# Keys of two heads side by side in the one-pass matmul type, y turned once and doubled, bias rows in three bf16 parts

## The chip, the cores and the metric

One core of a Trainium2 chip runs the whole program. The metric is the device time of one execution in microseconds (us). Five engines work side by side: TensorE (PE in the profile, with its weight loads as PEld), VectorE (DVE), ScalarE (ACT), GpSimd (POOL) and SyncE (SP, which issues DMAs). They meet at semaphores only.

## The reference

64 sequences of 128 tokens, model width 64, go through one layer of a small language model:

- **Token part.** An embedding of the token plus a sum over neighbour embeddings weighted by a 128x128 distance matrix; a linear map, LayerNorm with scale and shift, SiLU, a linear map `w2` with bias `b2`. The result is h.
- **Attention part.** y = LayerNorm(h). Eight heads of width 32 with query, key and value weights and biases. Query i sees the odd keys j < i and itself. softmax, weighted sum of values, output map `W_O` with bias `b_O`; the result is added to h.
- **Expert part.** A second LayerNorm, a gate with softmax that picks two of 16 experts for every token, and the weighted sum of the two experts' outputs SiLU(x w1) * (x w2) w3, added to h.

All of it is float32.

## The kernel before, in words

Tokens of a sequence lie on the 128 partitions, even ones first, odd ones behind. Four batches (sequences) make a **group**; there are 16 groups. The main loop (`body` on each engine) makes 16 passes. In pass g, group g does its softmax and its attention, group g+1 its token part and the first half of its attention (y, keys, diagonal, values), and group g-1 its gate and the sending of its rows to the experts' sorted buffer. After the passes the experts' stage runs over the sorted rows (36 steps of four tiles), and a last stage adds the picked rows and stores. The order on each engine is written out by hand; an engine executes its list strictly in order, and each step begins with waits on semaphores.

The steps that the change and the prediction touch, all of the group that comes next unless said otherwise:

- `y_norm` (DVE, line 1383) makes `y_tok`, the normalized h with a 1 in the last column. `att_y` (PE, 640) turns it, two batches at a time, into bank `ps_g0`; `att_yt` (ACT, 1071) copies it to `y_t`. `split_y` (DVE, 1391 and 1394) cuts y into a high part (upper bits) and a rest beside each other, `turn_parts` (PE, 667) turns these four 128x128 blocks into bank `ps_g1`, and ACT (1075) copies them to `parts_t` in the one-pass float type fp32r. `turn_parts` waits until DVE's `slots` (1546) has read the other numbers that lie in `ps_g1`.
- `keys` (PE, 575, the line of a helper that issues most matmuls): y times the product of key and query weights, per head. The weights `a_bd` hold a head's 64x64 matrix twice on the diagonal, so that one plain-float32 matmul of 128 columns does a head for the two batches of each pair. Eight such matmuls, four to each of the banks `ps_g0` and `ps_g1`; ACT (1080) copies each bank to `g_sb`.
- `even_qk` and `values` (PE, 575) take `parts_t` with high and low weights in the one-pass type; `products` (DVE, 1400) and ACT's copies (1086, 1093 to 1099) follow.
- `scores` (PE, 575): the mask, in bf16 through an identity, and then `y_t` against `g_sb`: 64 rows, 512 columns, one matmul for each batch of a pair. DVE takes the row maxima (1418) and subtracts them (1428).
- `attend` (PE, 575): probabilities times values into `ps_z`. `turn_z` (PE, 770) turns the normalized result, ACT (1118) copies it to `zt`, and `project_out` (PE, 575) multiplies by `W_O`. For each of its two batches a matmul of `ones_row` with `bo_rows` comes first: the bias in two rows (a cut one and its rest), 128 columns in the one-pass type. `tok_w2` begins with the same for `b2`, 512 columns.
- `add_attention` (DVE, 1464) adds the output, for the group of the pass. Behind its first call stands `slots` (1546 to 1554), which computes where the rows of the group before go; POOL's `send` (530) issues eight indirect DMAs with them.

A pass of PE ends: `project_out(g,0)`, `att_y`, `turn_parts`, `attend(g,2)`, `attend(g,3)`, `keys` twice, `even_qk` twice, `values 0`, `turn_z(g,1)`, `values 1`, `project_out(g,1)`, `values 2` and `3`, `diagonal`.

## Time and profile before

| | us |
|---|---|
| median of 3 runs | 1122.56 (1120.24 to 1131.3) |
| the profiled execution | 1121.56 |
| its span, first to last instruction | 1119.7 |
| PE busy | 809.8 (72% of the span) |
| DVE, ACT, POOL busy | 404.2, 353.1, 408.1 |
| mean granted TensorE clock | 0.746 of full speed |

The span is what the trace covers; 1.9 us of the execution lie around it. Busy times of engines overlap. The granted clock is 1.00 at 2.4 GHz and 0.50 at 1.2 GHz, so a mean of 0.746 says that about half of the span ran at half speed.

### The profile page before, as it was taken

How to read it: one execution, taken by the hardware profiler on the slowest of the kernel's cores; microseconds unless marked ns; L12 is line 12 of the kernel's file. 1: busy time of each engine (PE TensorE's matmuls, PEld its weight loads, DVE VectorE, ACT ScalarE, POOL GpSimd, SP SyncE). 2: the span in 40 equal slices, each digit the busy share in tenths (PEclk: the TensorE clock that was granted, in tenths of full speed). 3: DMA queues.
4: the chain of work that ended last, by engine and by line, in shares of the span. 5: the costliest groups of instructions: out<-in, count | busy, mean ns of one | idle time of the engine just before them, and what ended most of it. 6: DMA issues, size and time to landing. Idle time of an engine off the chain costs nothing.

```text
span 1119.7 us, 15915 instructions
## 1 busy us (share of the span) xinstructions
PE 809.8 (72%) x4184; PEld 609.9 (54%) x4201; DVE 404.2 (36%) x1029; ACT 353.1 (32%) x854; POOL 408.1 (36%) x536
## 2 busy tenths in 40 slices
PE   4787788888787888788887788887156555666650
PEld 3565565655566556565665556555045545556540
DVE  4435425254452635425354352532311111111113
ACT  2543424334333333424334333331022222222210
POOL 6304152232513225142241523124324454554560
PEclk9988858868868788758888868685577686666765
DMA  7401010100101001010100100000222222222007
GB/s 128 96 1 29 10 38 0 38 19 19 38 0 38 19 19 31 7 38 6 32 24 14 38 0 19 0 19 17 68 63 59 58 53 58 57 52 59 24 23 229
DMA packets 72776, 43.12 MB, mean 39 GB/s; under 512 B 30962, under 2 KB 65778, under 8 KB 72754
## 3 DMA queue, kind: packets, MB, share of 16 engines
q1 hardware_dynamic: 61844, 28.91, 10.7%
q0 software_dynamic: 8704, 13.26, 3.8%
q10 hardware_dynamic: 2206, 0.68, 0.2%
q8 instruction: 11, 0.18, 0.1%
q14 instruction: 11, 0.09, 0.0%
HBM read 25.35 MB, written 17.47 MB: 38 GB/s over the span
## 4 chain that ended last, share of the span: by engine, by line
PE 54%; another core or an unknown queue 15%; DVE 10%; issue 9%; ACT 7%; SPq 2%; DMA 2%; POOL 1%; DVEq 0%; ACTq 0%; POOLq 0%
PE ps_z L575 21%; PE bank L575 17%; PE ps_scores L575 8%; PE bank L748 4%; DVE row_max L1418 3%; DVE probs L1428 2%; ACT probs_t L1112 2%; ACT zt L1118 1%; PE bank L770 1%; PE bank L667 1%; POOL expert_out L565 1%; DMA ew_high<-expert_out 1%; ACT probs L1228 1%; PE bank L936 1%
## 5 line engine op out<-in xcount | busy, mean ns | idle before, releaser
L565 POOL DMA_INDIRECT expert_out<-y_rows,ends x144 | 138.3, 960 | 151.6 <-DVE y_rows L1664 102.9
L530 POOL DMA_INDIRECT sorted_rows<-rows,slot_u x128 | 125.3, 979 | 135.6 <-issue 112.4
L497 POOL COPY picked_before<-picked_all 128x16 bf16<-128x16 bf16 x16 | 8.5, 530 | 364.3 <-DVE picked L1515 364.3
L575 PE MATMUL bank<-ew_sb,probs 128*128 x288 | 57.9, 362 | 69.7 <-ACT probs L1228 65.2
L575 PEld LDWEIGHTS ps_z<-v_odd,probs_t 128*128 128x128 f32 x512 | 94.3, 275 | 21.2 <-issue 16.4
L575 PE MATMUL ps_z<-v_odd,probs_t 128*128 128x66 f32 x512 | 100.7, 363 | 0.7 <-DVE resid L1464 0.7
L575 PEld LDWEIGHTS bank<-ew_sb,probs 128*128 128x128 f32 x288 | 51.9, 265 | 80.7 <-issue 80.4
L1112 ACT ACTIVATE probs_t<-bank 128x512 f32<-128x512 f32 x64 | 37.9, 592 | 119.2 <-PE bank L748 117.4
L748 PE MATMUL bank<-ident,probs 128*128 128x128 f32 x256 | 51.7, 337 | 22.1 <-ACT zt L1118 12.5
L916 PE MATMUL bank<-ident,pads 128*128 128x128 f32 x144 | 30.6, 352 | 43.9 <-issue 22.3
L575 PE MATMUL ps_z<-pv_even,ident 64*64 64x264 f32 x128 | 61.2, 571 | 0.0
L575 PE MATMUL ps_z<-wo_sb,zt 128*128 128x128 f32 x256 | 60.3, 373 | 0.0
L1664 DVE TENSOR_TENSOR y_rows<-bank,ends 128x256 f32<-128x256 f32 x36 | 15.3, 425 | 120.8 <-PE bank L575 84.8
L748 PEld LDWEIGHTS bank<-ident,probs 128*128 128x128 f32 x256 | 37.6, 177 | 34.7 <-issue 33.3
L1418 DVE TENSOR_REDUCE row_max<-ps_scores 128x16 f32<-128x1024 f32 x32 | 39.2, 1225 | 39.2 <-PE ps_scores L575 39.2
L916 PEld LDWEIGHTS bank<-ident,pads 128*128 128x128 f32 x144 | 23.2, 188 | 48.8 <-issue 48.8
L575 PE MATMUL bank<-qkv_high,parts_t 128*128 128x256 f32 (+1 forms) x128 | 39.8, 337 | 13.1 <-DVE qk_prod L1400 10.1
L575 PEld LDWEIGHTS ps_z<-wo_sb,zt 128*128 128x128 f32 x256 | 45.1, 250 | 5.8
L1464 DVE TENSOR_TENSOR resid<-ps_z,resid 128x256 f32 (+1 forms) x32 | 13.6, 425 | 93.7 <-PE ps_z L575 93.7
L575 PE MATMUL ps_scores<-g_sb,y_t 64*128 64x512 f32 x128 | 45.6, 796 | 0.0
L575 PEld LDWEIGHTS bank<-y_t,a_bd 128*128 128x128 f32 x256 | 39.6, 244 | 7.9 <-issue 7.9
L575 PE MATMUL bank<-y_t,a_bd 128*128 128x128 f32 x256 | 43.0, 337 | 0.0
(253 smaller groups left out, 1697.7 us busy)
## 6 DMA issues: line engine op xcount, KB each, us to landing
pads<-sorted_rows SPq DMA_DIRECT2D x144, 65.0 KB
rel_sb<-_fside_BSS_rel_dist_dram SPq DMA_DIRECT2D x32, 128.0 KB, 2.6
ids_sb<-in_x_dram SPq DMA_DIRECT2D x16, 200.0 KB
expert_out<-y_rows,ends POOLq DMA_INDIRECT x144
ew<-in_L_ffn_w_dram SPq DMA_DIRECT2D x4, 512.0 KB, 8.7
sorted_rows<-rows,slot_u POOLq DMA_INDIRECT x128
ew<-expert_out SPq DMA_DIRECT2D x4, 512.0 KB
ew_high<-expert_out SPq DMA_DIRECT2D x4, 512.0 KB
```

Source lines behind the costliest of these rows:

```text
L530: pool.indirect_dma_start(sorted_rows, bass.IndirectOffsetOnAxis(ap=slot_u[:, k, b:b + 1], axis=0), rows[:, k, b, :], None).then_inc(rows_ ...
L565: pool.indirect_dma_start(expert_out, bass.IndirectOffsetOnAxis(ap=ends[:, q, u, 1:2].bitcast(U32), axis=0), y_rows[:, q, u, :], None).the ...
L575: return pe.matmul(out, lhsT, rhs, start=start, stop=stop, skip_group_check=True)
L667: last = pe.transpose(ps_g1[:, b * P:(b + 1) * P], y_parts[:, b, :, :].rearrange("p i f -> p (i f)"), ident[:])
L748: last = pe.transpose(ps_pt[:, j * P:(j + 1) * P], probs[:, p, par, j * P:(j + 1) * P], ident[:])
L770: last = pe.transpose(ps_pt[:, (2 * par + c) * P:(2 * par + c + 1) * P], zn[:, par * H + 4 * c:par * H + 4 * c + 4, :], ident[:])
L916: last = pe.transpose(ps_g0[:, u * P:(u + 1) * P], x_rows[:, q, u, 0:2 * D], ident[:])
L1112: act.activation(probs_t[:, b % 2, :, :].rearrange("p j t -> p (j t)"), ps_pt[:], ACT.Copy)\
L1418: dve.tensor_reduce(row_max[:, p, :], s, AXX, ALU.max).then_inc(max_step[p], 1)
L1428: dve.tensor_tensor(probs[:, p, :, :].rearrange("p c (h k) -> p (c h) k", h=H), s, bc(row_max[:, p, :], HALF), ALU.subtract).then_inc(sub_ ...
L1464: dve.tensor_tensor(r, ps_z[:, :, 3 * P:4 * P], r, ALU.add).then_inc(h2_ready[p], 1)
L1664: dve.tensor_tensor(y_rows[:, q, :, :], bank, ends[:, q, :, 0:1].broadcast_to([P, 4, D]), ALU.mult).then_inc(o_ready[q % 2], 1)
```

## The change

`keys` no longer uses the block-diagonal float32 weights. The product of key and query weights of two heads (r and r+4) stands side by side in 128 columns, its 64 rows twice one below the other, and is split into `a_high` and `a_low`, both in the one-pass type. The moving operand is `parts_t` (high part of y on rows 0 to 63, rest on rows 64 to 127), for four batches at once: 256 columns. Eight matmuls as before.

y is turned once: `y_norm` writes it twice side by side, four transposes (`turn_y`) bring both copies to `ps_g1`, ACT copies them into the one-pass type (`high_parts`) and again in full (`whole_y`), and DVE subtracts on the lower 64 rows, so that `parts_t` holds high part and rest. `att_y`, the bit cut and the rest before the transposes go away. `scores` now goes by batch and by pair of heads: four matmuls of 256 columns in place of two of 512. The bias rows become three rows of bf16 at partitions 0, 32 and 64, with `ones_row` in bf16 too. On DVE `split_y` stands behind `add_attention(g,0)` and `slots`, in the prologue `qkv_parts` and the new `key_parts` stand ahead of it.

```diff
-        y_tok = sb("y_tok", [P, GB, D])
-        y_parts = sb("y_parts", [P, GB, 2, D])
+        y_tok = sb("y_tok", [P, GB, 2, D])
-        y_t = sb("y_t", [P, NP, P])
-        g_sb = sb("g_sb", [P, H, NP, HALF])
+        y_t = sb("y_t", [P, GB, P])
+        g_sb = sb("g_sb", [P, 4, GB, HALF])
...
-            step(pool.memset(a_bd[:], 0.0))
...
-            def att_y(g):
+            def turn_y(g):
                 wait(pe, y_ready, g + 1)
-                pair_transposes(ps_g0, y_tok).then_inc(y_psum, 1)
-            def turn_parts(g):
-                wait(pe, y_split, g + 1)
                 wait(pe, v_ready[3], g)
                 wait(pe, slot_ready, g - 1)
                 for b in range(GB):
...
             def keys(g, i):
-                wait(pe, yt_ready, g + 1)
-                if i == 1:
-                    wait(pe, parts_ready, g + 1)
-                for h in range(4):
-                    last = mm(ps_g[i][:, h * P:(h + 1) * P], a_bd[:, 4 * i + h, :], y_t[:, :, HALF:P],
-                              start=(h == 0))
+                wait(pe, parts_ready, g + 1)
+                if i == 0:
+                    wait(pe, gz_ready, g + 1)
+                for r in (2 * i, 2 * i + 1):
+                    for w in (a_high, a_low):
+                        last = mm(ps_g[i][:, r % 2 * 2 * P:(r % 2 + 1) * 2 * P], w[:, r, :].bitcast(F32R),
+                                  parts_t[:, :, HALF:P].bitcast(F32R), start=(r == 2 * i and w is a_high))
...
+                for c in range(2):
+                    mm(ps_scores[:, c, :], ident_b[:], causal[:], stop=False)
                 for par in range(2):
-                    mm(ps_scores[:, par, :], ident_b[:], causal[:], stop=False)
-                for par in range(2):
-                    at = slice(par * D, (par + 1) * D)
-                    last = mm(ps_scores[:, par, :], y_t[at, p, 0:P], g_sb[at, :, p, :], start=False)
+                    b = 2 * p + par
+                    for c in range(2):
+                        at = slice(c * D, (c + 1) * D)
+                        last = mm(ps_scores[:, c, par * 2 * P:(par + 1) * 2 * P], y_t[at, b, :], g_sb[at, :, b, :],
+                                  start=False)
...
-                    mm(out, ones_row[0:33, :].bitcast(F32R), bo_rows[0:33, :, :].rearrange("p i f -> p (i f)").bitcast(F32R),
-                       stop=False)
+                    mm(out, ones_row[0:65, :], bo_rows[0:65, :, :].rearrange("p i f -> p (i f)"), stop=False)
...
+            def high_parts(g):
+                wait(act, parts_psum, g + 1)
+                wait(act, v_psum[1], 2 * g)
+                wait(act, qk_psum[1], g)
+                act.activation(parts_t[:].rearrange("p b t -> p (b t)").bitcast(F32R), ps_g1[:], ACT.Copy)\
+                   .then_inc(y_high, 1)
+            def whole_y(g):
+                wait(act, parts_psum, g + 1)
                 wait(act, s_psum[1], g)
+                act.activation(y_t[:].rearrange("p b t -> p (b t)"), ps_g1[:], ACT.Copy).then_inc(yt_ready, 1)
...
+            def key_parts():
+                dve.wait_ge(act_const, 1)
+                for r, bank in enumerate((ps_z[:, 0, :], ps_z[:, 1, :], ps_g1, ps_pt)):
+                    ins = dve.tensor_tensor(a_low[:, r, :].bitcast(F32R), bank[:, 0:2 * D], a_high[:, r, :], ALU.subtract)
+                step(ins)
...
             def split_y(g):
+                wait(dve, y_high, g + 1)
+                wait(dve, yt_ready, g + 1)
+                low = parts_t[D:2 * D, :, :]
+                dve.tensor_tensor(low.bitcast(F32R), y_t[D:2 * D, :, :], low, ALU.subtract).then_inc(parts_ready, 1)
...
             h_stats(0)
+            qkv_parts()
             y_norm(0)
+            key_parts()
             split_y(0)
-            qkv_parts()
             out_weights()
```

## Rows read from the trace of the kernel before

**Rows 1.** The page: busy us, share of the span, instructions.

```profile
PE 809.8 (72%) x4184; PEld 609.9 (54%) x4201; DVE 404.2 (36%) x1029; ACT 353.1 (32%) x854; POOL 408.1 (36%) x536
```

**Rows 2.** Windows, four passes: us, busy us by engine (instructions), clock, DMA.

```profile
123.00:171.00 48.00, 41.97 (x190) 29.79 (x189) 20.80 (x52) 16.06 (x41) 16.01 (x21) 0.68 0.07 22
...
458.00:505.00 47.00, 41.05 (x185) 29.27 (x185) 20.32 (x51) 15.76 (x39) 16.00 (x21) 0.67 0.08 23
505.00:553.00 48.00, 38.67 (x228) 28.70 (x229) 21.32 (x54) 19.91 (x53) 15.94 (x21) 0.83 0.07 22
...
695.00:744.00 49.00, 43.49 (x186) 31.20 (x187) 20.73 (x53) 15.69 (x39) 11.68 (x17) 0.63 0.03 11
```

**Rows 3.** Chain of waits, 362 to 603 us: start us, us, what.

```profile
457.67 2.67 PE ps_scores L575 x5
...
553.36 2.67 PE ps_scores L575 x5
```

**Rows 4.** Timeline, first kind of pass, its end: start us, us, engine, line, operation.

```profile
449.27 0.96 POOL L530 DMA_INDIRECT sorted_rows<-rows,slot_u  x1 [0.30 <-issue]
450.36 0.60 ACT L1118 ACTIVATE zt<-bank 128x512 f32<-128x512 f32 x1 [3.24 <-remote]
...
451.01 0.44 PE L575 MATMUL ps_z<-bo_rows,ones_row 33*128 33x128 f32 x1 [2.76 <-ACT zt L1118]
...
451.37 1.23 PE L575 MATMUL ps_z<-wo_sb,zt 128*128 128x128 f32 x4
```

**Rows 5.** Timeline, PE alone, the same pass: output bias, keys, even keys and queries.

```profile
436.05 0.32 PE L575 MATMUL ps_z<-bo_rows,ones_row 33*128 33x128 f32 x1
436.31 0.71 PE L575 MATMUL ps_z<-wo_sb,zt 128*128 128x128 f32 x4
...
442.38 2.05 PE L575 MATMUL bank<-y_t,a_bd 128*128 128x128 f32 x16
444.23 0.39 PE L575 MATMUL bank<-parts_t,qkv_high 128*128 128x256 f32 x1
...
444.69 0.28 PE L575 MATMUL bank<-parts_t,qkv_low 128*128 128x256 f32 x1
```

**Rows 6.** Timeline, PE alone, second kind of pass: the same, and short bf16 matmuls.

```profile
495.29 3.74 PE L575 MATMUL bank<-y_t,a_bd 128*128 128x128 f32 x16
...
508.16 0.84 PE L575 MATMUL bank<-table_b,one_hot 100*128 100x128 bf16 x12
```

**Rows 7.** Timeline, POOL and ACT of that pass: its last send, its copy of zt.

```profile
499.18 0.96 POOL L530 DMA_INDIRECT sorted_rows<-rows,slot_u  x1 [0.30 <-issue]
...
502.12 0.60 ACT L1118 ACTIVATE zt<-bank 128x512 f32<-128x512 f32 x1 [0.20 <-PE bank L770]
```

**Rows 8.** Timeline, first kind of pass: from y to the keys.

```profile
436.88 0.42 DVE L1383 TENSOR_TENSOR y_tok<-resid,rs_b 128x252 f32<-128x252 f32 x1 [0.80 <-ACT rs_b L1053]
...
438.07 0.42 DVE L1464 TENSOR_TENSOR resid<-ps_z,resid 128x256 f32 x1
...
438.77 0.63 PE L667 MATMUL bank<-ident,y_parts 128*128 128x128 f32 x4 [0.65 <-DVE slot L1546]
...
440.30 1.08 POOL L530 DMA_INDIRECT sorted_rows<-rows,slot_u  x1 [5.47 <-issue]
```

**Rows 9.** Timeline, the first scores of that pass: loads and matmuls.

```profile
410.53 0.51 PEld L575 LDWEIGHTS ps_scores<-g_sb,y_t 64*128 64x128 f32 x4 [0.84 <-issue]
410.54 2.08 PE L575 MATMUL ps_scores<-g_sb,y_t 64*128 64x512 f32 x4
```

**Rows 10.** Groups by line: xcount, busy us, mean ns, idle before.

```profile
L1441 DVE TENSOR_TENSOR pv_even<-v_even,p_diag 64x528 f32<-64x528 f32 x32 | 22.1, 692 | 0.6 <-ACT p_diag L1107 0.6
```

**Rows 11.** Timeline of the prologue: POOL fills a_bd, DVE splits weights.

```profile
10.69 0.95 POOL L442 MEMSET a_bd<- 128x1024 f32 x1
...
27.56 1.08 DVE L1346 COPY qkv_w<-ps_scores 128x256 f32<-128x256 f32 x3
...
30.73 0.29 DVE L1313 TENSOR_REDUCE wo_mean<-wo_sb 128x2 f32<-128x128 f32 x1
```

More of the change, by code:

```diff
@@ L204, in lm_tower_kernel @@
         hidden_t = probs[:, 0, :, :].rearrange("p c (v f) -> p c v f", v=4)
-        hidden = g_sb[:].rearrange("p (i u) c k -> p i u (c k)", i=2)
+        hidden = g_sb[:].rearrange("p (i r) (e b) k -> p i (r e) (b k)", i=2, e=2)
         y_rows = sb("y_rows", [P, QB, 4, D])
@@ L244, in lm_tower_kernel @@
         diag_psum, diag_ready = sem("diag_psum"), sem("diag_ready")
-        v_psum = sem("v_psum")
+        v_psum = [sem(f"v_psum{par}") for par in range(2)]
         v_ready = [sem(f"v_ready{b}") for b in range(GB)]
@@ L256, in lm_tower_kernel @@
                 "z_step", "zn_ready", "zt_psum", "zt_ready", "wo_psum", "h2_ready"))
-        y2_split, y_cut, y_split, parts_psum, parts_ready = (sem(n) for n in (
-            "y2_split", "y_cut", "y_split", "parts_psum", "parts_ready"))
+        y2_split, y_high, parts_psum, parts_ready = (sem(n) for n in (
+            "y2_split", "y_high", "parts_psum", "parts_ready"))
         y2_ready, y2_psum, y2t_ready, gate_psum, pick_step, gap_ready, ex_ready = (sem(n) for n in (
@@ L328, in _ @@
             load(wo_sb[:, :, 0, :], W_O.rearrange("(c h) d m -> (h d) c m", c=2))
-            for i in (0, 32):
+            for i in (0, 32, 64):
                 load(bo_raw[i:i + 1, 0, :], row(b_O))
@@ L435, in _ @@
             step(pool.memset(eps_col[:], EPS))
-            step(pool.memset(y_tok[:, :, D - 1:D], 1.0))
+            step(pool.memset(y_tok[:, :, :, D - 1:D], 1.0))
             assert n == TOK_AT, n
@@ L747, in turn_probs @@
                 for j in range(4):
-                    last = pe.transpose(ps_pt[:, j * P:(j + 1) * P], probs[:, p, par, j * P:(j + 1) * P], ident[:])
+                    c, at = j // 2, (2 * par + j % 2) * P
+                    last = pe.transpose(ps_pt[:, j * P:(j + 1) * P], probs[:, p, c, at:at + P], ident[:])
                 last.then_inc(pt_psum, 1)
@@ L817, in _ @@
             key_query()
-            att_y(0)
-            pe.wait_ge(act_const, 1)
-            turn_parts(0)
+            pe.wait_ge(dve_const, KEY_AT)
+            turn_y(0)
             keys(0, 0)
             keys(0, 1)
-            pe.wait_ge(dve_const, QKV_AT)
             even_qk(0, 0)
@@ L863, in body @@
                 if there(g, 1):
-                    att_y(g + 1)
-                    turn_parts(g + 1)
+                    turn_y(g + 1)
                 attend(g, 2)
@@ L996, in _ @@
                 load_tok(w2_bd[i * D:(i + 1) * D, i, 0, :], w2)
-                load_tok(b2_raw[32 * i:32 * i + 1, 0, :], row(b2))
+            for i in (0, 32, 64):
+                load_tok(b2_raw[i:i + 1, 0, :], row(b2))
             act.add_instruction(mybir.InstLoadActFuncSet(
@@ L1006, in key_query @@
                 for r, bank in enumerate((ps_z[:, 0, :], ps_z[:, 1, :], ps_g1, ps_pt)):
-                    for i in range(2):
-                        at = slice(i * D, (i + 1) * D)
-                        last = act.activation(a_bd[at, r::4, i * D:(i + 1) * D],
-                                              bank[at, 0:2 * D].rearrange("p (c f) -> p c f", c=2), ACT.Copy)
+                    last = act.activation(a_high[:, r, :].bitcast(F32R), bank[:, 0:2 * D], ACT.Copy)
                 last.then_inc(act_const, 1)
@@ L1090, in values @@
                 bank = ps_g[b % 2]
-                wait(act, v_psum, g * GB + b + 1)
+                wait(act, v_psum[b % 2], 2 * g + b // 2 + 1)
                 wait(act, z_done[b], g)
@@ L1291, in table_weights, with cut_row @@
                 assert n == FILM_AT
+            def cut_row(rows, raw):
+                step(dve.tensor_copy(rows[:], raw[:]))
+                for at in (slice(32, HALF), slice(HALF, 96)):
+                    ins = dve.tensor_tensor(raw[at, :, :], raw[at, :, :], rows[at, :, :], ALU.subtract)
+                step(ins)
+                for at in (slice(32, HALF), slice(HALF, 96)):
+                    ins = dve.tensor_copy(rows[at, :, :], raw[at, :, :])
+                step(ins)
+                at = slice(HALF, 96)
+                step(dve.tensor_tensor(raw[at, :, :], raw[at, :, :], rows[at, :, :], ALU.subtract))
+                step(dve.tensor_copy(rows[at, :, :], raw[at, :, :]))
             def tok_weights():
@@ L1411, in score_views, with by_bank @@
                 return (ps_scores[:].rearrange("p c (h k) -> p (c h) k", h=H),
-                        diag_s[:, 2 * p:2 * p + 2, :].rearrange("p b h -> p (b h)"))
+                        diag_s[:, 2 * p:2 * p + 2, :].rearrange("p b (c r) -> p c b r", c=2))
+            def by_bank(row):
+                return row.rearrange("p (c b r) -> p c b r", c=2, b=2)
             def row_maxima(g, p):
@@ L1602, in body @@
                     y_norm(g + 1)
-                    split_y(g + 1)
                 add_attention(g, 0)
@@ L1606, in body @@
                     slots(g - 1)
+                if there(g, 1):
+                    split_y(g + 1)
                 denominators(g, 1)
```

87 lines of the change are left out of this document (35 added, 52 removed).

## The prediction

> **What bounds the kernel now.** The page first: PE is busy 72% of the span and no other engine above 36% [rows 1], so an edit that takes work off PE looks like time. Busy shares mix stages, so I went to windows of single passes, then to the chain of waits, then to the timeline of one pass.
>
> The windows show two kinds of pass. In the one from 458 to 505 us the clock was 0.67 and PE was busy 41.05 us; in the next it was 0.83 and PE was busy 38.67 us [rows 2]. From first scores to first scores these two took 553.36 - 457.67 = 95.69 us, 47.85 each [rows 3], so a clock well up hardly shortens them. Something else than PE's speed closes the first kind (fast clock, 12 of 16 passes); the second kind is at 0.63 to 0.68, 4 passes, the first and the last of them shown [rows 2].
>
> The timeline shows it. At the end of a first-kind pass ACT's copy of zt sat idle 3.24 us and began at 450.36, right behind the last of POOL's eight sends (449.27 + 0.96 = 450.23), and PE idled 2.76 us for it [rows 4]. No wait in the code joins the two: zt waits for PE's transposes, which had been issued by then. The trace doesn't say who holds it back, but the end of the sends is where it comes free. The sends begin at 440.30, after `slots`, after `add_attention(g,0)` at 438.07 [rows 8], after `project_out(g,0)`. So the loop that closes a first-kind pass is: output projection, its addition on DVE, slots, eight sends (10 us), zt, the other projection, values, scores. PE's work between the sends' start and their end is **covered**, and the keys lie there (442.38 to 444.43 [rows 5]). In the second kind PE runs at half speed over the keys (3.74 us [rows 6]), the last send ends at 499.18 + 0.96 = 500.14, and zt comes 2 us later, at 502.12, with 0.20 us of idle [rows 7]. There PE's own work closes the pass.
>
> **The change part by part**, per pass.
>
> *Output bias.* Four matmuls of 128 columns leave the one-pass type for bf16. Now one takes 0.26 us at full clock until the next matmul starts (436.05 to 436.31 [rows 5]) and 0.36 at half (451.01 to 451.37 [rows 4]). The nearest bf16 row, twelve of 128 columns, gives 0.84 / 12 = 0.07 at full clock [rows 6], so some 0.13 at half. That is -0.2 each at full and -0.23 to -0.3 at half. Both projections lie on the loop, two biases each: in a first-kind pass -0.4 in front of the sends and -0.5 behind zt; in a second-kind pass the clocks change places. **-0.9 in either.** For `b2` columns and passes over them stay as they are: 0, at most -0.2.
>
> *Keys.* Eight matmuls of 256 one-pass columns for eight float32 ones of 128, which stand in the trace as 16. The shape exists already: the first set of `even_qk` has its fourth start 0.46 us behind its first [rows 5], 0.15 a step, so eight make 1.2. Keys take 1.85 now (442.38 to 444.23), so -0.6 at full clock; at half, by 3.74 / 2.05, -1.2, and at most -1.7 if half the columns is half the time. First kind: **0, covered by the sends**; were the cover gone, -0.6. Second kind: on the path.
>
> *y.* Two of six transposes go: of 0.63 for four [rows 8], 0.3 at full, 0.6 at half. `turn_y` still waits for `slots`, so in the first kind nothing is won there. What is new is a chain in series behind it: ACT copies 128x512 twice (0.60 each, the size of zt's copy [rows 4], 0.2 more than the 256-wide copy it replaces, estimated by width), DVE subtracts 64x512 (at most 0.69, the row for 64x528 [rows 10]), then the keys, which now wait for `parts_ready` from the first one on. 439.40 + 1.2 + 0.7 + 0.2 of hops = 441.5. PE is in `attend(g,2)` and `(g,3)` until 442.38 [rows 5], so it is hidden with 0.9 us to spare. Queued behind the subtraction on DVE stand `denominators(g,1)`, which need that attend anyway; queued behind the longer copies on ACT is the fourth copy of probabilities, for which `attend(g,3)` waits: up to 0.2 later, also under the sends. On DVE y_norm grows from 0.42 to about 0.7 and the two split steps no longer stand ahead of `add_attention`, so slots is not held back by DVE and the 0.4 of the bias arrives at the sends. POOL and SP run the same list in the passes.
>
> *Scores.* Eight issued matmuls of 256 columns where four of 512 stand, for each of two calls. The four last 2.08 us together at half clock, 1.04 for two [rows 9]. A record of the keys, 128 columns, takes 3.74 / 16 = 0.234 at half [rows 6], so 512 columns take 0.94, and 1.04 fits two at once (64 rows each) with 0.1 to spare for a pair. Columns stay the same; the pairs double. Below: 0, half the columns take half the time. Above: two more pairs per call pay that 0.1, or 0.05 at full clock, in two calls: +0.3 a pass. I take +0.3, because the keys' records are the nearest to matmuls this short. By the Trainium skill ("TensorE: Matmul & The Clock Gate", Part 3, on what overlaps) a weight load runs beside a matmul only when the row groups differ; then the later loads of a call lie open, and two such pairs of loads come in with the change: the sum would be 1123 (worked out under the rivals). The trace differs: all four loads are done 0.51 us after the first began, while the first two matmuls run on [rows 9]; the sum goes by the row.
>
> *Prologue.* DVE's weight split (27.56 to 30.73 [rows 11]) moves ahead of y_norm, and four subtractions follow; `out_weights` (now from 30.73) and its longer bias cut come behind `split_y`. y_norm started at 26.3, so y and everything behind it start some 3 us later; keys are then shorter by 1.2, and POOL's 0.95 fill of a_bd goes. **+1.5**, between 0 and +3. The two extra loads of bias rows hide under waits for larger ones.
>
> *Sum.* First kind: -0.9 + 0.3 = -0.6, and 12 passes make -7. Second kind: in front of zt PE loses 0.5 (bias), 0.6 (transposes), 1.2 (keys), but zt can't come before the sends' end, 500.14 - 0.5 = 499.6, which caps it at -2.5; with -0.4 behind zt and +0.3 that is -2.4. I count half, -1.2, for the clock of this pass rises only around the end of the keys (3.74 us, then 0.28 a matmul as in the fast pass), and shorter keys may let it rise later. 4 passes make -5. -7 - 5 + 1.5 = -10.5. The profiled execution took 1121.56 us (span 1119.7 and 1.9 around it), 1.0 under the median. 1121.56 - 10.5 = **1111**; with the ends above (scores and prologue 0, second kind whole: -0.9 x 12 - 2.7 x 4 = -22; second kind nothing, prologue +3: -4) 1100 to 1118. Of the PE work removed by these steps, 14 for the bias, 12 for the keys and 6 for the transposes, two thirds would not show.
>
> **Rivals.**
>
> *Absorbed.* The two kinds of pass last equally long at clocks of 0.67 and 0.83, as if what is won before a clock change were given back after it. Then only the prologue shows: 1123. For it: rows 2 and 3. Against: the loop named above has no slack where the bias stands.
>
> *The wait at zt goes.* If less dense PE work ends the late release, the 2.76 us idle goes in 12 passes, 33 us, and perhaps the half-speed stretch behind it: 1111 - 33 = 1078. Against: it ended with the sends, and those stay.
>
> *Scores lose their pairs.* Now two run at once. If eight run one behind another, each with half the columns of one now, a call takes twice as long: +2.1 at half and some +1.05 at full clock, both ahead of the row maxima, which wait for them. 3.15 x 16 = 50, less the 0.3 already in: 1111 + 50 - 5 = 1156. It decides at the pairs' start times: any call with pairs starting together refutes it. Against: two row halves alternate as now.
>
> *Loads of scores lie open.* Four loads take 0.51 at half clock [rows 9], 0.25 for a pair, 0.13 at full. If the shorter matmuls no longer cover them, two more pairs per call make 0.5 + 0.26 = +0.76 a pass: 1111 + 12 = 1123. Rows 9, where loads run under matmuls, speak against it. The Trainium skill's rule cited above would make it so in every kernel.
>
> *Less dense work, lower clock.* Every pass becomes the second kind for longer, with PE at half for so much longer that each loses 2 us: +32, 1143. For it: the kinds differ by the clock alone, so small shifts decide. Against: passes at 0.67 weren't longer.
>
> **How the numbers follow.** Chances: the sum 0.45 (0.26 of it under 1111.3, 0.19 above), absorbed 0.22, wait at zt gone 0.13, pairs lost 0.07, loads open 0.06, lower clock 0.07. About 1% is what a measurement of this kernel tells from no change. Faster: 0.26 + 0.13 = 0.39, and 0.03 from absorbed passes that keep a part = 0.42. Within 1%: 0.19 + 0.19 + 0.06 = 0.44. Slower: 0.14. The predicted time is the sum's. The range takes in the sum's ends, absorbed and open loads and half of the case without the wait, and leaves out the two slow ones: 1084 to 1130.
>
> **What would show it.** Keys: eight matmuls, about 1.2 us at full clock. Output bias: 0.07 to the next matmul. Sends starting 0.4 earlier against the end of the pass's first scores; zt still at the last send's end. Scores: pairs at equal starts, 2.1 to 2.4 us at half. First scores of the first pass 1.5 later than now. Wrong, if zt's idle is gone, if PE waits for `parts_ready`, or if passes are still 47.8 apart.

## The result, and the profile after

The changed kernel takes **1094.25 us** (median of ten runs, 1076.07 to 1102.5) where the kernel before took 1122.88 beside it: ratio **0.965, 95% interval 0.958 to 0.973**. The forecast was 1111 us; 1094 lies inside its range, but the gain is 28.6 us where the sum had 10.5. The ratios in this document leave out runs over 1.5% longer than the fastest of the same kernel, so they differ from those of the medians (here 0.975); for one kernel (e10) too few were left, and there the ratio is that of the medians.

The profiled execution took 1098.91 us, 22.65 less than that of before. From first row maxima to first row maxima (DVE, the operation that begins a pass in this account), with the rows of DVE that bound it:

```profile
41.70 1.23 DVE L1418 TENSOR_REDUCE row_max<-ps_scores 128x16 f32<-128x1024 f32 x1 [1.42 <-PE ps_scores L575]
...
80.81 1.23 DVE L1418 TENSOR_REDUCE row_max<-ps_scores 128x16 f32<-128x1024 f32 x1 [0.39 <-PE ps_scores L575]
...
747.11 1.23 DVE L1418 TENSOR_REDUCE row_max<-ps_scores 128x16 f32<-128x1024 f32 x1 [0.48 <-PE ps_scores L575]
```

Above the kernel before, below the changed one: the timeline's start, duration, engine, line, operation, and in brackets the idle time ahead of it.

```profile
45.77 1.22 DVE L1430 TENSOR_REDUCE row_max<-ps_scores 128x16 f32<-128x1024 f32 x1 [2.80 <-PE ps_scores L572]
...
81.87 1.23 DVE L1430 TENSOR_REDUCE row_max<-ps_scores 128x16 f32<-128x1024 f32 x1 [0.65 <-PE ps_scores L572]
...
728.72 1.23 DVE L1430 TENSOR_REDUCE row_max<-ps_scores 128x16 f32<-128x1024 f32 x1 [2.32 <-PE ps_scores L572]
```

So the prologue is 45.77 - 41.70 = 4.07 us **longer**, the first pass 36.10 instead of 39.11 (-3.0), the fourteen passes behind it 646.85 instead of 666.30 (**-19.45**, from 47.6 to 46.2 each), and what follows the last first row maxima, experts and all, 4.3 shorter (span 1096.9 to 1119.6). The page's line of busy times, against [rows 1], would say that PE lost 17.5 us:

```profile
PE 792.3 (72%) x4152; PEld 622.0 (57%) x4169; DVE 409.5 (37%) x1025; ACT 352.7 (32%) x850; POOL 406.6 (37%) x535
```

What matters is in the windows. For each stretch: its length, busy time of PE, PEld, DVE, ACT, POOL (instructions), granted clock, DMA share, GB/s. First the kernel before, one pass of each kind of [rows 2], each with its **tail**, the stretch from the second copy of zt to the next row maxima:

```profile
508.28:556.05 47.77, 38.27 (x207) 27.41 (x207) 20.90 (x54) 17.86 (x46) 15.94 (x21) 0.79 0.07 22
546.02:556.05 10.03, 9.05 (x41) 6.46 (x43) 1.03 (x4) 4.39 (x14) 0.00 (x0) 0.53 0.02 7
460.36:508.28 47.92, 41.81 (x207) 30.65 (x208) 20.99 (x54) 17.82 (x46) 16.00 (x21) 0.71 0.08 22
502.12:508.28 6.16, 5.69 (x45) 4.24 (x47) 1.29 (x5) 4.29 (x14) 0.00 (x0) 1.00 0.00 0
```

The first kind has the sends at full clock and then a tail at half; the second has half clock through the sends and a tail at full. That is why both last the same: they pay the half clock in different places. The changed kernel, three passes in a row, then their tails:

```profile
497.04:544.53 47.49, 38.07 (x205) 29.18 (x205) 21.04 (x52) 17.86 (x46) 15.91 (x21) 0.72 0.08 22
544.53:590.10 45.57, 38.80 (x205) 29.81 (x206) 21.18 (x52) 17.87 (x46) 15.97 (x21) 0.69 0.08 23
590.10:633.72 43.62, 34.38 (x205) 25.86 (x205) 21.04 (x53) 17.89 (x46) 15.90 (x21) 0.81 0.08 24
535.36:544.53 9.17, 8.19 (x45) 6.67 (x47) 1.03 (x3) 4.27 (x14) 0.00 (x0) 0.50 0.00 0
584.48:590.10 5.62, 4.78 (x45) 3.90 (x47) 1.03 (x3) 4.27 (x14) 0.00 (x0) 1.00 0.00 0
625.44:633.72 8.28, 7.29 (x45) 5.74 (x47) 1.03 (x4) 4.37 (x14) 1.05 (x2) 0.61 0.05 16
```

The last of the three is of the first kind (43.62), the middle one of the second (45.57), and the first is of a **third kind** that the profile of before has nowhere: half clock through most of the sends and again in the tail (47.49; the granted clock is 0.69 from the first send to zt and 0.50 in the tail). The fourteen passes are three of the first kind (43.6 to 45.2 us), six near the second (45.4 to 46.4) and five of the third (47.4 to 49.6); the kernel before had nine and four, and one at 44.98. Cut at four starts of the trace (row maxima, first output bias, first send, second zt), in us:

| pass | front | bias to sends | sends to zt | tail | sum |
|---|---|---|---|---|---|
| before, first kind, at 508.28 | 23.42 | 4.25 | 10.07 | 10.03 | 47.77 |
| after, first kind, at 590.10 | 23.05 | 3.74 | 8.56 | 8.27 | 43.62 |
| before, second kind, at 460.36 | 24.22 | 5.57 | 11.97 | 6.16 | 47.92 |
| after, second kind, at 544.53 | 23.72 | 4.74 | 11.50 | 5.62 | 45.58 |
| after, third kind, at 497.04 | 23.13 | 3.73 | 11.45 | 9.17 | 47.48 |

Like for like a pass gained 4.1 us (first kind) or 2.3 (second), not 0.6 and 1.2. Had all fourteen gained that, 14 x 2.3 to 4.1 = 33 to 58 us would show; 19.45 do, mostly because the third kind gives 2 to 4 us back in five of them.

### The profile page after: what moved, and what is told of

It reads as the page before. It is cut to its first block, busy times and chain, and to the rows that moved or that the text cites. A ratio compares the mean times of both kernels' runs of the same rounds, so it can differ in the third digit from the quotient of the medians.

```text
span 1097.0 us, 15818 instructions
## 1 busy us (share of the span) xinstructions
PE 792.3 (72%) x4152; PEld 622.0 (57%) x4169; DVE 409.5 (37%) x1025; ACT 352.7 (32%) x850; POOL 406.6 (37%) x535
## 4 chain that ended last, share of the span: by engine, by line
PE 45%; issue 21%; SPq 14%; DVE 10%; ACT 6%; another core or an unknown queue 2%; DMA 1%; DVEq 0%; POOL 0%; ACTq 0%; POOLq 0%
PE ps_z L572 18%; PE bank L572 14%; SPq L366 8%; PE ps_scores L572 6%; PE bank L747 5%; DVE row_max L1430 3%; SPq L361 3%; ACT probs_t L1107 2%; PE bank L769 2%; DVE probs L1441 2%; ACT zt L1113 1%; PE bank L661 1%; DMA ew_high<-expert_out 1%; SPq L277 1%
## 5 line engine op out<-in xcount | busy, mean ns | idle before, releaser
L572 PEld LDWEIGHTS ps_z<-v_odd,probs_t 128*128 128x128 f32 x512 | 100.4, 291 | 24.6 <-issue 17.0
L572 PE MATMUL ps_z<-v_odd,probs_t 128*128 128x66 f32 x512 | 106.9, 380 | 3.0 <-ACT probs_t L1107 2.1
L747 PE MATMUL bank<-ident,probs 128*128 128x128 f32 x256 | 56.4, 361 | 21.5 <-ACT zt L1113 12.4
L572 PE MATMUL ps_z<-pv_even,ident 64*64 64x264 f32 x128 | 65.2, 605 | 0.0
L911 PE MATMUL bank<-ident,pads 128*128 128x128 f32 x144 | 33.5, 378 | 42.3 <-DMA pads<-sorted_rows 21.1
L747 PEld LDWEIGHTS bank<-ident,probs 128*128 128x128 f32 x256 | 41.1, 190 | 35.2 <-issue 33.8
L572 PE MATMUL ps_z<-wo_sb,zt 128*128 128x128 f32 x256 | 54.0, 361 | 0.0
L572 PE MATMUL ps_scores<-g_sb,y_t 64*128 64x256 f32 x256 | 44.8, 478 | 0.0
L1441 DVE TENSOR_TENSOR probs<-ps_scores,row_max 128x1024 f32<-128x1024 f32 x32 | 39.2, 1225 | 3.7
L1230 ACT ACTIVATE probs_t<-ps_z 128x512 f32<-128x512 f32 x18 | 10.7, 597 | 90.9 <-remote 66.8
```

The costliest lines, as they stand in the source:

```text
L572: return pe.matmul(out, lhsT, rhs, start=start, stop=stop, skip_group_check=True)
L747: last = pe.transpose(ps_pt[:, j * P:(j + 1) * P], probs[:, p, c, at:at + P], ident[:])
L911: last = pe.transpose(ps_g0[:, u * P:(u + 1) * P], x_rows[:, q, u, 0:2 * D], ident[:])
L1441: dve.tensor_tensor(probs[:, p, :, :].rearrange("p c (h k) -> p (c h) k", h=H), s, bc(row_max[:, p, :], HALF), ALU.subtract).then_inc(sub_ ...
```

## The experiments

**Each part alone.** e1 is the kernel before with the bias edits only, e2 the changed kernel without them.

```diff
 e1  -mm(out, ones_row[0:33, :].bitcast(F32R), bo_rows[0:33, ...].bitcast(F32R), stop=False)
     +mm(out, ones_row[0:65, :], bo_rows[0:65, ...], stop=False)        # likewise b2; keys, y, scores as before
 e2  the reverse of it in the changed kernel
```

e1: 

> The kernel before with the bias rows in three bf16 parts; keys, y and scores as before. Theory A (zt comes free when PE's queued semaphore increments get through late in the sends; the shorter keys let some of them pass sooner, and the bias only adds its 0.9 us a pass): -0.9 x 16 = -14 us and about +1 in the prologue, ratio to before 0.988; zt still about 0.1 us behind the end of the sends where the clock is full. Theory B (the bias made the whole gain, as it lies twice on the loop): ratio 0.965 to 0.975. Theory C (PE's summed work is the bound, each us taken from it shows): 14 of 32 us removed, so 0.44 of the gain, ratio 0.985.

e2: 

> The changed kernel with the old two-row float32r bias; keys of two heads, one turn of y and scores by 256 columns as in the change. Theory A: zt is released a step (1.44 us) sooner in full-clock passes and keys save 1.2 us in the half-clock ones: 16 x -1.3 = -21 us and +3 in the prologue, ratio to before 0.984. Theory B: nothing from the keys, ratio 1.00. My forecast's step (keys covered by the sends, 0 in twelve passes): -5 + 1.5 us, ratio 0.997. Theory C: 18 of 32 us removed, 0.56 of the gain, ratio 0.98.

Measured: e1 **0.979** (0.971 to 0.986), e2 **1.009** (1.004 to 1.013). The bias alone gave more than the forecast's 0.988, and the keys alone nothing. So the times lie nearest to theory B's, and theory C falls with e2. But e2's trace has what theory A said: in its four passes with the clock full at the sends, zt came 2.1 to 2.9 us *ahead* of the end of the last send. Here is one, the turning of zt on PE, its copy on ACT, and POOL's last sends:

```profile
454.52 0.61 PE L771 MATMUL bank<-ident,zn 128*128 128x128 f32 x4
...
455.61 0.60 ACT L1115 ACTIVATE zt<-bank 128x512 f32<-128x512 f32 x1 [1.58 <-PE bank L771]
...
456.25 0.96 POOL L529 DMA_INDIRECT sorted_rows<-rows,slot_u  x1 [0.30 <-issue]
...
457.52 0.95 POOL L529 DMA_INDIRECT sorted_rows<-rows,slot_u  x1 [0.30 <-issue]
```

zt starts at 455.61, the last send ends at 457.52 + 0.95 = 458.47. Theory A fails in e1, though: with the old keys, zt is 0.8 to 1.4 us ahead in six of e1's nine such passes, where it had zt behind. In e2's profiled execution the fourteen passes are 10.7 us shorter than before's; the prologue (+3.5), the first pass (+4.1) and the stretch behind the passes (+3.4) took it back.

**Is zt released by the count of PE's increments?** e3 and e4 put one more into PE's queue ahead of the one that zt waits for, and take one away.

```diff
 e3  +first = both_parts(...) of values(0);  +if b == 0: first.then_inc(spare, 1)
 e4  -values(0)'s .then_inc(v_psum[0], 1)   # ACT's order already implies it
```

e3: 

> The changed kernel; the first matmul group of values(0) increments a semaphore that nobody waits for, so one more PE increment stands in the queue ahead of the one that zt waits for. No matmul is added. Theory A: zt one step of 1.44 us later wherever ACT waits for it, 16 x 0.7 to 1.44 = +11 to +23 us over the changed kernel, ratio to before 0.975 to 0.986. Theories B and C, and the rival that zt is tied to the end of the sends by itself: as the changed kernel, 0.965.

e4: 

> The changed kernel; values(0) of the passes no longer increments its own semaphore (ACT, which had waited for it, has already waited for zt's transposes behind it in PE's order). So one PE increment fewer stands ahead of zt's. Theory A: zt one step of 1.44 us sooner where it waits on the queue, 16 x 0.7 to 1.44 us, ratio to before 0.945 to 0.955. Theories B and C, and the rival that zt is tied to the end of the sends by itself: as the changed kernel, 0.965.

Measured: e3 **0.957** (0.950 to 0.964), e4 **0.965** (0.959 to 0.971). One more isn't slower and one fewer isn't faster; in both, zt comes 2.1 to 2.9 us ahead of the end of the sends in full-clock passes. The theory's count falls.

**Does the clock set the time of a pass?** PE idles behind `values(1)` for zt, and in the front for the gate's operand. Both idle stretches are filled with matmuls that nobody reads, in either kernel.

```diff
 e5 (before), e6 (after)
   +wait(pe, resid_set, g + 2)
   +for _ in range(10): mm(ps_tok[:], ident_b[:], causal[:])     # ahead of project_out(g, 1)
 e7 (before), e8 (after): also
   +keep_streaming(g, 7)                                         # ahead of gate(g - 1)
```

e5: 

> The kernel before with ten matmuls (bf16, 512 columns, into a bank that nobody reads) on PE between values(1) and the second output projection, where PE idles 2 to 3.4 us for zt. Theory D (a pass's time is set by where the clock is half; in the kernel before the idle at zt is followed by a tail from zt to the next row maxima of 10.03 us at half clock in 10 of 14 passes, against 6.17 at full): the tails come down to 6.2, 10 x 3.8 = -38 us, less some 10 us for passes in which PE didn't idle there, ratio to before 0.965 to 0.98. Theory E (the half-clock tail is not due to the idle): 1.00 to 1.01, since the added matmuls fill idle time or delay the projection.

e6: 

> The changed kernel with the same ten matmuls in the same place. Theory D: tails of 8.3 to 9.7 us at half clock in 8 of 14 passes come down to 5.6, 8 x 3.5 = -28 us, less 10, ratio to before 0.94 to 0.955; against the filled kernel before (e5) the change is then worth only what its work is: -0.9 us a pass for the bias and +4 in the prologue, 0.985 to 0.995. Theory E: 0.965 to 0.975.

e7: 

> As e5, and seven more such matmuls ahead of the gate's in the front of the pass, where PE idles 1.86 us and the clock is half for 10.2 us behind it. Theory D: the front (row maxima to the first output projection) goes from 23.4 us to 20 to 21.5, 14 x 2 to 3 = -28 to -42 us beyond e5, ratio to before 0.93 to 0.95. Theory E: as e5 or slower.

e8: 

> The changed kernel with both fillings. Theory D: front 23.1 us to 20 to 21.5, 28 to 42 us beyond e6, ratio to before 0.905 to 0.93, and 0.985 to 0.995 of e7. Theory E: as e6 or slower.

Measured: e5 **1.034** (1.024 to 1.043), e6 **0.934** (0.926 to 0.941), e7 **0.952** (0.945 to 0.958), e8 **0.909** (0.903 to 0.915; 1010.3 us). Windows of a pass and its tail, e5, then the same of e6, then two whole passes, e7 and e8:

```profile
333.78:384.23 50.45, 44.81 (x218) 32.17 (x217) 20.90 (x54) 17.78 (x46) 15.98 (x21) 0.70 0.07 21
375.88:384.23 8.35, 8.03 (x56) 5.13 (x57) 1.30 (x5) 4.26 (x14) 0.00 (x0) 1.00 0.00 0
```

```profile
380.44:421.42 40.98, 33.67 (x211) 24.59 (x209) 21.02 (x54) 17.94 (x46) 15.95 (x21) 0.88 0.09 26
414.97:421.42 6.45, 6.09 (x53) 4.37 (x51) 1.02 (x4) 4.40 (x14) 1.84 (x2) 1.00 0.09 31
```

```profile
353.10:393.32 40.22, 33.56 (x225) 23.18 (x224) 21.04 (x54) 17.80 (x46) 16.22 (x21) 1.00 0.09 26
```

```profile
485.97:523.71 37.74, 31.09 (x219) 21.99 (x217) 21.05 (x54) 17.81 (x46) 16.47 (x21) 1.00 0.09 28
```

In all four the tails of the fourteen passes are at full clock, as theory D said, but for one of 0.91 in e7 and one of 0.90 in e8. But e5's expectation fell: with its tails at full clock, 13 of 14 passes of the kernel before went into the second kind, with half clock from the front through the sends. There PE hadn't idled for zt, so the ten matmuls lie on the path: the tail is 8.35 where it had been 6.16. The changed kernel with the same filling settled in the first kind instead, twelve passes near 41 us. With the front filled too, the mean front falls from 23.5 us, in either kernel, to 19.8 (e7) and 19.7 (e8).

e7 and e8 also give the change its price without the clock: two passes wholly at 1.00, 40.22 and 37.74, are 2.48 apart (front 0.10, bias to sends 0.66, sends to zt 1.45, tail 0.27). The others wholly at 1.00 take 39.65 to 40.99 us in e7 and 37.70 to 38.21 in e8. So theory D's other forecast, that the change takes only 0.5 to 1.5% from a kernel filled alike, missed: by medians e8 is 0.955 of e7.

**The parts with the clock held up.** e9 and e10 are e1 and e2 with both fillings.

e9: 

> The bias edit alone (e1) with both fillings, so that the clock is mostly full. Theory F (at full clock each part shows its own worth: the bias -0.4 us ahead of the sends and -0.4 to -0.5 behind zt): 15 x -0.85 = -13 us against the filled kernel before, ratio to before 0.935 to 0.945 where that one had 0.952; zt 0 to 0.7 us ahead of the end of the sends as there. Theory G (the parts only shift the pattern of the clock): anything between 0.91 and 0.955, with half-clock time a pass (5.6 us in e7, 7.3 in e8) moving with it.

e10: 

> Keys, y and scores of the change without the bias (e2), with both fillings. Theory F: sends 0.3 us sooner (DVE's split no longer ahead of the addition) and zt 1.4 to 2.8 us ahead of the end of the sends where it was 0 to 0.7, so -1.3 us a pass, -20 in all, +4 in the prologue: ratio to before 0.935 to 0.945. My forecast's step (keys covered by the sends): 0.955, no better than the filled kernel before. Theory G: anything between 0.91 and 0.96.

Measured: e9 **0.925** (0.917 to 0.933), e10 0.946 (medians). By medians the filled kernels stand at 0.956 with neither part, 0.927 with the bias, 0.946 with the keys, 0.912 with both: the bias takes 2.9%, the keys 1.0%, the product of the two would be 0.918. Unfilled, by medians too, the bias gives 0.986, the keys 1.009, both 0.975: the product would be 0.995. So the whole times about add in the filled kernels and don't in the others. But the filled ones ran on two chips, e10's six runs lie between 1047 and 1092 us, and e9 and e10 still have half clock at the sends in ten of fourteen passes. The bias gave more than theory F's sum, the keys less.

The passes wholly at full clock price the parts otherwise. With the bias alone there are two (39.52 and 39.95 us), with the keys alone three (38.61 to 39.81). One of each, e9, then e10:

```profile
256.65:296.60 39.95, 32.71 (x223) 22.62 (x225) 20.84 (x53) 17.81 (x46) 16.02 (x21) 1.00 0.09 27
```

```profile
259.86:298.47 38.61, 32.41 (x221) 22.89 (x222) 21.05 (x52) 17.88 (x46) 16.46 (x21) 1.00 0.09 28
```

Against the passes of e7 and e8 above, the keys are worth about 1 us there and the bias about 0.5, both together 2.4: at full clock **the parts don't add either**. From the first send to zt these passes take 9.25 to 10.77 us with neither part, 10.03 and 10.09 with the bias, 8.70 to 8.73 with the keys. So there it is the keys' edit (with y's turn, the scores and DVE's order) that brings zt forward, by some 1.3 us: in e10's full-clock passes zt is 1.2 us ahead of the sends' end, in e9's 0.1 to 0.2 behind.

**Does a shift of the pattern alone move the time?** e11 takes two of the six streaming matmuls out of the front of the kernel before, ahead of an idle stretch.

```diff
 e11 -keep_streaming(g, 6)
     +keep_streaming(g, 4)
```

e11: 

> The kernel before with four instead of six of the matmuls that keep PE streaming ahead of the gate's; PE idles 1.86 us right behind them for ACT, so by the path the two cost and give nothing: ratio 1.00 if times are sums over the path (no theory of the clock). Theory D (passes repeat where the clock falls and rises at fixed places of a pass, and a shift of a few tenths of a us moves a pass to another repeat): off from 1.00 by 1.5% or more, either way; by the longer idle rather slower, 1.015 to 1.03.

Measured: **0.997** (0.992 to 1.001). Theory D in this form missed. The trace, of an execution of 1141.14 us, suggests why: of its fourteen passes ten are of the second kind now (47.6 to 48.9 us) and two of the first, but in the kernel before these kinds last equally long. Moving between them costs nothing there; in the changed kernel the kinds differ by up to 4 us.

**Do the sends hold zt?** e12 is e8 with four of the eight sends held until zt is copied.

```diff
 e12  send(g - 2, 0, 4)
     +wait(pool, zt_ready[1], g)
     +passed_by(pool)                                              # counts the wait
      send(g - 2, 4, 8)
```

e12: 

> The changed kernel with both fillings, and POOL's last four sends held until zt is copied, so that only four stand ahead of zt. Theory H (zt is held back by the sends that run while PE's increments go out; the first four don't hold it): zt 6.8 us behind the first send in every pass with the keys at full clock, where e8 has 6.5 to 10, mean pass 1.5 to 2 us shorter, ratio to before 0.885 to 0.895. Rival (the tail's increments are then held back in their turn by the second four): as e8, 0.91, or slower, up to 0.94.

Measured: **0.939** (0.932 to 0.945), slower than e8. PE's turning, ACT's copy and POOL's sends around it:

```profile
443.93 0.96 POOL L527 DMA_INDIRECT sorted_rows<-rows,slot_u  x1 [0.30 <-issue]
...
445.80 0.61 PE L771 MATMUL bank<-ident,zn 128*128 128x128 f32 x4
...
446.45 0.60 ACT L1119 ACTIVATE zt<-bank 128x512 f32<-128x512 f32 x1 [1.16 <-PE bank L771]
...
447.86 0.96 POOL L527 DMA_INDIRECT sorted_rows<-rows,slot_u  x1 [2.97 <-ACT zt L1119]
```

zt starts 0.04 us behind the end of PE's transposes (445.80 + 0.61 = 446.41), 6.44 us behind the first send. So **sends under way hold zt back**, and with only four ahead of it zt starts as soon as PE is done: theory H is right in that. Its time was not: the tail is 7.8 to 8.2 us in every pass, at full clock, where e8 has 5.6 to 8.2 (mean 6.4). The second four sends now lie there, as the rival had it. Nine fronts also take 21.3 to 21.7 us, where the other five and most of e8's have 19.6.

**Which bias, whose order, and are the keys covered?**

```diff
 e13 (before) b2_rows alone in three bf16 parts;  e14 (before) bo_rows alone
 e15 (e1)  -    split_y(g + 1)                  # ahead of add_attention(g, 0) and slots(g - 1)
           +    split_y(g + 1)                  # behind them
 e16 (after)  keys(g + 1, 1)
             +for _ in range(6): mm(ps_tok[:], ident_b[:], causal[:])
              even_qk(g + 1, 0)
```

e13: 

> The kernel before with only the b2 row (tok_w2, one matmul of 512 columns a pass) in three bf16 parts. Theory J (it lies on the path to the first zt, though the forecast put it at 0): from row maxima to the first output bias 0.2 to 0.3 us less a pass at equal clocks (23.42 before, 23.08 to 23.18 in the run with both biases), tail and sends as before; ratio 0.99 to 1.00. My forecast: 23.42 as before, ratio 1.00.

e14: 

> The kernel before with only the output bias in three bf16 parts. Theory J: front 23.42 us as before; the tail from zt to the next row maxima 5.6 at full clock and 9.2 at half, as in the run with both biases (6.17 and 10.03 before), so 0.55 to 0.85 a pass; from the first bias to the sends 4.25 us at full clock as before, since DVE's split of y stands ahead of the addition there; ratio 0.98 to 0.99. My forecast's sum: 0.4 off ahead of the sends and 0.5 behind zt, ratio 0.988.

e15: 

> Both biases in bf16 parts, and DVE's split of y behind the addition and the slots, as the change has it; keys and y as before. Theory K (the parts don't add because bias alone meets DVE's split and the order alone meets PE's bias): first bias to sends 3.75 to 3.9 us at full clock, where either alone has 4.25 to 4.27. The split's result comes later, so y's transposes, attend and the keys start up to 1.5 us later. Rival (something else of the new y makes the 0.5): 4.25 stays. Ratio 0.97 to 0.985 either way.

e16: 

> The changed kernel with six bf16 matmuls of 512 columns (1.3 us at full clock) behind the keys, so that even_qk and all behind it are as late as with the old keys and more. Theory A2 (shorter keys free zt, since fewer of PE's increments fall into the late part of the sends): in passes with the clock full at the sends, zt 0 to 0.7 us ahead of the sends' end, where the changed kernel and its variants have 1.3 to 2.85; ratio 0.975 to 0.985. My forecast's step (keys covered by the sends): zt where it was, ratio as the changed kernel, 0.957 to 0.965.

Measured: e13 **0.998** (0.992 to 1.003), e14 **0.995** (0.990 to 1.000), e15 **1.000** (0.996 to 1.005), e16 **1.007** (1.000 to 1.013).

e13, e14: with 10.24 us of half clock in the front both have fronts of 23.22 to 23.27 where before has 23.42; 0.2 each, so b2's share of it isn't told apart from the other's. e14's tails are 5.62 at full clock and 9.17 at half, and its bias to sends 4.26, as expected. The whole times leave open whether the two places add: 0.998 and 0.995 make 0.993 where e1 has 0.979, but by medians 0.992 and 0.989 make 0.981 where e1 has 0.986.

e15: bias to sends is 3.67 us at full clock. Bias alone has 4.27 and the keys' edit, which has the same new order, 4.25 with the old bias: theory K holds (its 3.75 to 3.9 was a little high), DVE's split and PE's bias hide each other. But the split's result is late, zt comes 3.3 to 3.7 us behind the sends, and the gain is gone.

e16: the 1.3 us behind the keys cost the **whole** gain, 1.007 against 0.965 (by medians 1.001). None of its passes has the sends wholly at full clock; thirteen are of the second kind, 46.1 to 47.7 us, a window of which and its tail read:

```profile
505.89:553.58 47.69, 41.32 (x212) 30.66 (x211) 21.13 (x52) 17.89 (x46) 15.98 (x21) 0.68 0.08 22
...
547.96:553.58 5.62, 5.26 (x50) 4.07 (x49) 1.03 (x3) 4.27 (x14) 0.00 (x0) 1.00 0.00 0
```

Theory A2's number for zt couldn't be read for want of such a pass, and its ratio was too low. That work behind the keys costs the kernel nothing is refuted; "covered by the sends" was said of passes with the sends at full clock, and here there are none.

**The changed kernel again, and a smaller filling.** e17 changes nothing; e18 is e8 with six filling matmuls at zt.

e17: 

> The changed kernel, nothing else. 0.957 to 0.972 of the kernel before, with passes of 43.6 us (sends at full clock, zt ahead of their end), 45.5 (half clock from the front through the sends, full in the tail) and 47.5 (half in both) in turn. If the ratio lies outside, the measurement of the change depends on the chip by more than its interval says.

e18: 

> As e8, with six matmuls instead of ten ahead of the second output projection. If six hold the clock through the tail: tails of 7.05 us, which e8 has where zt comes 2.8 us ahead of the sends' end and PE is still filling, become 6.2, ratio 0.900 to 0.909. If they don't: half-clock tails of 8.3 to 9.2 come back in several passes, ratio 0.915 to 0.93.

Measured: e17 **0.978** (0.971 to 0.985), e18 **0.911** (0.905 to 0.917; 1019.86 us beside 1125.3). e17's interval meets that of the first measurement only at its edge, so a ratio of this kernel carries to another chip within about 1% (by medians 0.972 here and 0.975 there); its passes are the three kinds, four of each and two others. Six hold the clock in most tails (two of 9.7 came back) and are as good as ten, in time between the two forecasts. **e8 and e18 beat both kernels**: by 9% that of before, by 6 to 7% the changed one.

## Why the prediction was wrong, point by point

- **Wrong: "zt comes free at the end of the sends", so keys count 0 in first-kind passes.** In eight of before's nine first-kind passes zt stood 0.1 to 0.2 us behind the last send's end, in one 1.3 us ahead. In the changed kernel it is 1.3 ahead in all three:

```profile
625.44 0.60 ACT L1113 ACTIVATE zt<-bank 128x512 f32<-128x512 f32 x1 [3.09 <-remote]
625.84 0.95 POOL L527 DMA_INDIRECT sorted_rows<-rows,slot_u  x1 [0.30 <-issue]
...
626.10 0.23 PE L572 MATMUL ps_z<-bo_rows,ones_row 65*128 65x128 bf16 x1 [2.28 <-issue]
...
626.16 0.66 PE L572 MATMUL ps_z<-wo_sb,zt 128*128 128x128 f32 x4
```

  This answers [rows 4], where ACT's copy stood behind the last send. Sends do hold zt (e12), but not always to their end, and at full clock the keys' edit shortens the way from the first send to zt by some 1.3 us (e10 against e7) where the sum had 0. In the time of the whole kernel the keys alone gave nothing (e2). The meeting of two times in one pass was taken for a rule. With zt earlier, and the bias shorter, the tail takes 8.27 us instead of 10.03, at a granted clock of 0.61 instead of 0.53. The sum also counted twelve first-kind passes; the trace has nine.
- **Mis-sized: the output bias.** Forecast -0.4 at full and -0.5 at half clock for the two of a projection, from the step behind each. The whole second projection at half clock, from its first bias to the next values, took 549.49 - 546.66 = 2.83 us before and takes 537.97 - 536.01 = 1.96 now:

```profile
546.66 0.47 PE L575 MATMUL ps_z<-bo_rows,ones_row 33*128 33x128 f32 x1 [3.44 <-ACT zt L1118]
547.07 1.22 PE L575 MATMUL ps_z<-wo_sb,zt 128*128 128x128 f32 x4
548.22 0.47 PE L575 MATMUL ps_z<-bo_rows,ones_row 33*128 33x128 f32 x1
...
549.49 0.56 PE L575 MATMUL bank<-qkv_high,parts_t 128*128 128x256 f32 x1
```

```profile
536.01 0.29 PE L572 MATMUL ps_z<-bo_rows,ones_row 65*128 65x128 bf16 x1 [2.95 <-ACT zt L1113]
536.09 1.17 PE L572 MATMUL ps_z<-wo_sb,zt 128*128 128x128 f32 x4
537.05 0.31 PE L572 MATMUL ps_z<-bo_rows,ones_row 65*128 65x128 bf16 x1
...
537.97 0.56 PE L572 MATMUL bank<-qkv_high,parts_t 128*128 128x256 f32 x1
```

  So **-0.87 at half**, of which 0.2 is in the four W_O matmuls ahead of the second bias (1.15 to 0.96), and by the same rows of second-kind passes (504.60 - 502.99) - (586.17 - 585.13) = 1.61 - 1.04, so -0.57 at full:

```profile
502.99 0.32 PE L575 MATMUL ps_z<-bo_rows,ones_row 33*128 33x128 f32 x1
...
504.60 0.36 PE L575 MATMUL bank<-qkv_high,parts_t 128*128 128x256 f32 x1
```

```profile
585.13 0.23 PE L572 MATMUL ps_z<-bo_rows,ones_row 65*128 65x128 bf16 x1 [1.19 <-ACT zt L1113]
...
586.17 0.36 PE L572 MATMUL bank<-qkv_high,parts_t 128*128 128x256 f32 x1
```

  That is -1.44 a pass, not -0.9: -23 us over 16 passes. e1 gave about that, but in part by luck: in its full-clock passes the share ahead of the sends doesn't arrive (bias to sends 4.27, before 4.25), and zt ahead of the sends' end makes up for it.
- **Right: DVE's order.** The split no longer ahead of the addition lets the bias's gain arrive at the sends: bias to sends 4.25 to 3.74. e15 shows it without the keys (3.67).
- **Wrong: half of the second kind.** Taken whole its forecast was -2.4; the table has -2.3. That they agree is partly luck: ahead of zt it forecast -2.3 and the table has -1.8, behind zt -0.1 and -0.5. Counting half for a clock that might rise later was a guess, and the place it looked at was the wrong one: what is given back is given back in the third kind.
- **Mis-sized: scores.** +0.3 a pass forecast, 0 measured. A call took 2.08 us at half clock [rows 9] and takes 2.08 now with eight matmuls; loads at full clock in the second line:

```profile
542.40 2.08 PE L572 MATMUL ps_scores<-g_sb,y_t 64*128 64x256 f32 x8
...
588.92 0.73 PEld L572 LDWEIGHTS ps_scores<-g_sb,y_t 64*128 64x128 f32 x8 [0.42 <-issue]
...
588.92 1.14 PE L572 MATMUL ps_scores<-g_sb,y_t 64*128 64x256 f32 x8
```

  That also ends two rivals, lost pairs and open loads. Eight loads are done 0.73 us after the first began, under 1.14 us of matmuls. By the Trainium skill ("TensorE: Matmul & The Clock Gate", Part 3, on what overlaps) loads run beside a matmul only where row groups differ; the keys of this kernel have weights of full height, and a load of one began at 619.38 and took 0.19 while the matmul of the one before it, from 619.28, ran 0.39. The measurement decides.
- **Right in size: keys.** Eight matmuls start between 619.28 and 620.22, a first step of 0.22 and then 0.12 each, so some 1.1 us where 1.2 were forecast. **y's chain** stayed covered in that pass: DVE's subtraction ended at 617.90 (617.21 + 0.69), 1.4 us ahead of the keys, 0.9 forecast.
- **Mis-sized: the prologue**, +4.07 where +1.5, at most +3, was forecast. DVE, the changed kernel:

```profile
32.64 0.69 DVE L1403 TENSOR_TENSOR parts_t<-y_t,parts_t 64x512 fp32r<-64x512 f32 x1 [2.42 <-ACT y_t L1071]
33.36 0.29 DVE L1318 TENSOR_REDUCE wo_mean<-wo_sb 128x2 f32<-128x128 f32 x1
...
36.22 0.67 DVE L1299 CAST bo_rows<-bo_raw 32x128 bf16<-32x128 f32 x1
37.07 0.97 DVE L1408 TENSOR_TENSOR qk_prod<-bank,k_even 128x256 f32<-128x256 f32 x2 [0.18 <-ACT k_even L1081]
```

  The subtraction waits 2.42 us for ACT with `out_weights` queued behind it (33.36, where [rows 11] has 30.73), the longer bias cut follows, and the products start behind both, at 37.07. Before, they started at 35.43, behind 2.76 us in which DVE idled; now 0.18 are left. The first scores then fell into half clock, for another 1.4 us (row maxima wait 2.80 us for them at a granted clock of 0.50, before 1.42 at 1.00).
- **The rivals.** "Absorbed" was half true: passes did get shorter, but the third kind gives back. "The wait at zt goes" named the right place, yet the wait didn't go: zt still waits 3.09 us. "Lower clock": the mean did fall, from 0.746 to 0.702 in the profiled executions, and the time fell too.

**Open** is what sets the moment within the sends at which zt comes free (it isn't the number of PE's increments ahead of it, e3 and e4, and not the keys alone, as e1 has it ahead with the old ones), and whether e13 and e14 add to e1. Why the parts don't add is shown in one place: bias and DVE's order, each alone, leave bias to sends at 4.25 to 4.27 and together make it 3.7 (e15). How much the clock's moves add to that isn't shown.

## What to carry to other kernels

When a pass has stretches at half and at full clock, cut it at a few fixed events and compare passes of the same kind: a sum over the path holds for one kind at most, and the time of the whole is the mix of kinds, which any edit can change. Two times that coincide in one view are no rule for what releases a wait; look for the passes in which they don't coincide, here the one with zt 1.3 us ahead, which the profile of before already had. To price a part, hold the clock up and compare passes that are wholly at full clock: the whole times of filled kernels put the bias first, those passes the keys. And filling PE's idle stretches was worth more here than the change, though filling one alone cost the kernel before 3.4%, with ten matmuls on the path in 13 of 14 passes, where it took about 3% off the changed one.

## What the hardware showed unexpectedly

- While POOL issues eight indirect sends, ACT's copy of PE's finished transposes starts late, by what means isn't shown: zt's copy began 2 us behind their end with eight sends (625.44 against 622.84 + 0.62 = 623.46) and 0.04 us behind it with four (e12).
- The clock fell behind PE's 1.86 us of idle in the front and was at half for 10.24 us; with the idle filled by seven matmuls that front ran at 1.00 in most passes and took 19.7 us on the mean instead of 23.5.
- A float32r bias matmul of 33 rows also lengthens the step of the float32 matmuls ahead of it (1.15 us for four, at half clock, against 0.96 ahead of a bf16 one).
